# Waits for small loads moved in the lead-in, and the last steps' pieces placed anew

## The diff under test

- ScalarE waits for the convolution's taps only where it first uses them (in the first key's tap), not ahead of all steps; VectorE scales them in step (-1, 3).
- VectorE splits the router's weights in step (-1, 2), ahead of the low half of the second half of the tokens.
- TensorE's router waits for each half of the tokens separately; the first half's logits go to another bank.
- The second part (the first query, first half) is taken and multiplied by the cosine in step (-1, 2) between the first hidden units, not in step (-1, 3).
- In the tail, output tiles 2 and 3 both stand in step 56, the hidden unit of step 58 stands behind its scores and value transposes, and VectorE makes the low half of an output ahead of the deferred hidden unit and of the adds.

```diff
@@ -211,7 +211,7 @@
         h_ps = [bank("h_ps0"), bank("h_ps1")]
         y_banks = [y_ps, h_ps[0], h_ps[1], y_ps]
         xt_ps = [part_ps, s_ps, o_ps, wo_ps]
-        lt_ps = [o_ps, wo_ps]
+        lt_ps = [s_ps, wo_ps]
 
 
         x_in = [sem(f"x_in{n}") for n in range(X_LOADS)]
@@ -283,9 +283,8 @@
 
         LAST = EXPERTS - 1
         TAIL = {55: [None, None, ("y", LAST, 0), ("y", LAST, 1)],
-                56: [None, None, None, ("y", LAST, 2)],
-                57: [None, None, ("y", LAST, 3), None],
-                58: [("h", 2, LAST, 1, 0), None, None, None],
+                56: [None, None, ("y", LAST, 2), ("y", LAST, 3)],
+                58: [None, ("h", 2, LAST, 1, 0), None, None],
                 59: [None, None, ("h", 2, LAST, 1, 1), None],
                 60: [None, None, ("h", 2, LAST, 1, 2), None],
                 61: [None, None, ("h", 2, LAST, 1, 3), None],
@@ -346,6 +345,9 @@
 
         def halves_of(layer):
             return (h1_hi, h1_lo) if layer == 1 else (h2_hi, h2_lo)
+
+        def taken_early(g, i):
+            return (g, i) == (-1, 3)
 
         def lead_in(g):
             return is_number(g) and g < 0
@@ -496,8 +498,8 @@
             def router():
 
                 pe.wait_ge(rwlo_done, 1)
-                pe.wait_ge(xlo_done, KC * HALVES)
                 for half in range(HALVES):
+                    pe.wait_ge(xlo_done, KC * (half + 1))
                     toks = slice(half * HALF, (half + 1) * HALF)
                     terms = [(a, b, k) for k in range(KC) for a, b in ((rw_hi, xn_hi), (rw_hi, xn_lo), (rw_lo, xn_hi))]
                     for n, (a, b, k) in enumerate(terms):
@@ -772,7 +774,6 @@
             act.wait_ge(zeroed, 3)
             for slot in (Q0_SLOT, Q1_SLOT, V_SLOT):
                 high_weights("wa", 0, slot)
-            act.wait_ge(taps_in, 32)
 
             def take(g, p):
 
@@ -844,6 +845,7 @@
 
                 half = PARTS[p][1]
                 if is_number(g) and g == 0 and half == 0:
+                    act.wait_ge(taps_in, 32)
                     act.wait_ge(taps_scaled, 1)
                 nc.scalar.activation(tap[:, :], k_raw[:, 1 + half * HALF:1 + (half + 1) * HALF], ACT.Copy,
                                      scale=conv[:, bass.ds(2 * g + 1, 1)]).then_inc(tap_done, 1)
@@ -870,7 +872,7 @@
                 if keys:
                     key_tap_waits(kg, kp)
                 pg, p = issued_before(g, i, 1)
-                if part_exists(pg):
+                if part_exists(pg) and not taken_early(g, i):
                     take(pg, p)
                 if not alone(*step_before(g, i)):
                     for unit in deferred(g, i):
@@ -908,12 +910,13 @@
                     high_values(g, 1)
                 if units[1]:
                     tanh(units[1])
+                if lead_in(g) and i == 2:
+                    high_x(1)
+                    take(0, 1)
                 if unit_exists(u2):
                     exponentials(i2, u2)
                 if units[1]:
                     high_unit(units[1])
-                if lead_in(g) and i == 2:
-                    high_x(1)
                 if units[2]:
                     tanh(units[2])
                 if units[2] and alone(g, i):
@@ -982,11 +985,13 @@
             moments(1)
             variances(1)
 
-            dve.wait_ge(rw_in, 16)
-            nc.vector.tensor_copy(rw_hi[:, :, :], rw_raw[:, :, :]).then_inc(rwhi_done, 1)
-            dve.wait_ge(rwhi_done, 1)
-            nc.vector.tensor_tensor(rw_lo[:, :, :], rw_raw[:, :, :], rw_hi[:, :, :].bitcast(F32),
-                                    ALU.subtract).then_inc(rwlo_done, 1)
+            def split_router():
+
+                dve.wait_ge(rw_in, 16)
+                nc.vector.tensor_copy(rw_hi[:, :, :], rw_raw[:, :, :]).then_inc(rwhi_done, 1)
+                dve.wait_ge(rwhi_done, 1)
+                nc.vector.tensor_tensor(rw_lo[:, :, :], rw_raw[:, :, :], rw_hi[:, :, :].bitcast(F32),
+                                        ALU.subtract).then_inc(rwlo_done, 1)
 
             def glink(ins):
 
@@ -1002,9 +1007,11 @@
                 nc.vector.tensor_tensor(expl[:, :, :], raw, lmax[:, :].unsqueeze(2).to_broadcast([P, TILES, EXPERTS]),
                                         ALU.subtract).then_inc(shifted, 2)
 
-            dve.wait_ge(taps_in, 32)
-            nc.vector.tensor_scalar(conv[:, 0:2 * KV_HEADS], conv[:, 0:2 * KV_HEADS], -SCALE, None,
-                                    ALU.mult).then_inc(taps_scaled, 1)
+            def scale_taps():
+
+                dve.wait_ge(taps_in, 32)
+                nc.vector.tensor_scalar(conv[:, 0:2 * KV_HEADS], conv[:, 0:2 * KV_HEADS], -SCALE, None,
+                                        ALU.mult).then_inc(taps_scaled, 1)
 
 
             pairs = "p t (i j) -> p t i j"
@@ -1182,23 +1189,27 @@
 
                 pg, p = issued_before(g, i, 1)
                 rotated = part_exists(pg) and PARTS[p][0] != V_SLOT
-                if rotated:
+                if rotated and not taken_early(g, i):
                     by_cos(pg, p)
-                if alone(*step_before(g, i)):
-                    for unit in deferred(g, i):
-                        low_unit(unit)
                 if lead_in(g) and i == 2:
                     normalise(1)
+                if lead_in(g) and i == 3:
+                    scale_taps()
                 _, i1, u1 = unit_at(g, i, -2)
                 if unit_exists(u1):
                     high_out(i1, u1)
+                if alone(*step_before(g, i)):
+                    if unit_exists(u1):
+                        low_out(i1, u1)
+                    for unit in deferred(g, i):
+                        low_unit(unit)
                 _, i3, u3 = unit_at(g, i, -3)
                 if unit_exists(u3):
                     add_out(g, i, i3, u3)
                 ga, ia, ua = unit_at(g, i, -1)
                 if unit_exists(ua) and ua >= LAST_PROBS:
                     low_probs(ia, ua)
-                if unit_exists(u1):
+                if unit_exists(u1) and not alone(*step_before(g, i)):
                     low_out(i1, u1)
                 if not alone(*step_before(g, i)):
                     for unit in deferred(g, i):
@@ -1219,7 +1230,9 @@
                     low_values(g, 1)
                 piece(1)
                 if lead_in(g) and i == 2:
+                    split_router()
                     low_x(1)
+                    by_cos(0, 1)
                 g0, i0, u0 = unit_at(g, i, 0)
                 if unit_exists(u2):
                     reciprocals(i2, u2)
```

## The computation

```python
xn = _layernorm(x, axis=-1)
x = x + attn(xn, ...) + ffn(xn, ...)
# attn: 16 query heads, 8 key/value heads, head size 128
qkv = hidden @ W_pack
q = _rope(q, cos, sin); k = _rope(k, cos, sin)
k = _causal_conv2(k, conv_k); v = _causal_conv2(v, conv_v)   # 2 taps per head
scores = einsum('bqhd,bkhd->bhqk', q, k) / sqrt(128)         # causal, window 128
out = softmax(scores) @ v;  out = out @ W_o
# ffn: 8 experts, top 4, inner size 512
gates = normalised top-4 of softmax(x @ router_w)
h1 = silu(x @ w1[e]); h2 = silu(h1 @ w2[e]); out += gates[:, e] * (h2 @ w3[e])
```

## Where the time went without the edit

| what | before |
|---|---|
| median of 3 runs | 642.41 us (641.46 to 642.69) |
| the profiled execution | 642.44 us, span 640.6 us |
| TensorE (PE) busy | 622.5 us, 97% of the span |
| VectorE (DVE) busy | 481.7 us, 75% |
| GpSimd (POOL) busy | 475.7 us, 74% |
| ScalarE (ACT) busy | 418.6 us, 65% |
| chain that ended last | PE 83%, DVE 7%, ACT 4%, issue 4%, DMA 1% |

### One profiled run, no edit

One profiled execution on the slowest core, in us unless ns is written; L12 is line 12 of the kernel. 1 busy time (PEld: TensorE's weight loads), 2 busy tenths in 40 slices (PEclk: granted clock), 3 DMA queues, 4 the chain that ended last, 5 costly groups with the idle time before them and its releaser, 6 DMA issues.

```text
span 640.6 us, 11224 instructions
## 1 busy us (share of the span) xinstructions
PE 622.5 (97%) x3704; PEld 547.5 (85%) x3704; DVE 481.7 (75%) x905; ACT 418.6 (65%) x954; POOL 475.7 (74%) x396
## 2 busy tenths in 40 slices
PE   8799999999999999999999999999999999998896
PEld 6477888898989889898898989889898988987886
DVE  6878587885888768786778758877787867888765
ACT  4766786666767666766767666776667667676550
POOL 3685879777897878868698678978778786976540
PEclk9999999999999999999999999999999999999999
DMA  7420111102021111101111020110212000000001
GB/s 257 145 99 1 50 34 67 34 1 66 19 65 34 32 53 62 38 2 43 42 67 33 2 67 17 67 33 2 73 32 77 3 1 18 1 1 1 9 18 42
DMA packets 23481, 27.33 MB, mean 43 GB/s; under 512 B 1920, under 2 KB 16768, under 8 KB 23424
## 3 DMA queue, kind: packets, MB, share of 16 engines
q1 hardware_dynamic: 23424, 26.60, 12.9%
HBM read 25.55 MB, written 1.05 MB: 42 GB/s over the span
## 4 chain that ended last, share of the span: by engine, by line
PE 83%; DVE 7%; ACT 4%; issue 4%; DMA 1%; SPq 1%; POOL 0%; DVEq 0%; ACTq 0%
PE h_ps L629 13%; PE h_ps L631 12%; PE h_ps L630 12%; PE part_ps L535 12%; PE wo_ps L602 6%; PE h_ps L663 6%; PE o_ps L587 6%; PE y_ps L663 6%; PE s_ps L550 2%; PE s_ps L549 2%; PE s_ps L548 2%; PE pt_ps L572 2%; DVE unit_sb L1152 1%; DMA conv<-in_L_attn_conv_v 1%; PE pt_ps L559 1%
## 5 line engine op out<-in xcount | busy, mean ns | idle before, releaser
L1152 DVE SCALAR_TENSOR_TENSOR unit_sb<-unit_sb,h_ps 128x512 f32<-128x512 f32 x128 | 87.5, 684 | 93.6 <-ACT unit_sb L856 93.6
L863 ACT CAST h_hi<-unit_sb 128x512 fp32r<-128x512 f32 x128 | 79.7, 622 | 63.1 <-DVE unit_sb L1152 61.6
L1326 POOL TENSOR_TENSOR h_lo<-unit_sb,h_hi 128x512 fp32r<-128x512 f32 x64 | 87.1, 1360 | 44.5 <-ACT h_hi L863 44.5
L629 PE MATMUL h_ps<-h_hi,w_hi 128*128 128x512 f32 x256 | 101.4, 396 | 0.8 <-POOL w_lo L1270 0.8
L630 PE MATMUL h_ps<-h_lo,w_hi 128*128 128x512 f32 x256 | 100.5, 392 | 0.0
L827 ACT ACTIVATE st<-st,low 128x128 f32<-128x128 f32 x128 | 50.4, 396 | 76.6 <-DVE low L1076 76.6
L631 PE MATMUL h_ps<-h_hi,w_lo 128*128 128x512 f32 x256 | 100.3, 392 | 0.0
L1318 POOL TENSOR_TENSOR pt_lo<-pt,pt_hi 128x512 fp32r<-128x512 f32 (+1 forms) x62 | 79.5, 1282 | 25.7 <-ACT pt_hi L835 25.7
L1270 POOL TENSOR_TENSOR w_lo<-w_raw,w_hi 128x512 fp32r<-128x512 f32 x62 | 93.3, 1519 | 4.0 <-ACT w_hi L750 3.5
L856 ACT ACTIVATE unit_sb<-h_ps 128x512 f32<-128x512 f32 x128 | 76.2, 595 | 30.7 <-PE h_ps L631 29.3
L1294 POOL TENSOR_TENSOR rot_sin<-swapped,sin_sb 128x512 f32<-128x512 f32 x48 | 62.4, 1301 | 32.4 <-ACT swapped L793 30.7
(11 more groups left out here) (149 smaller groups left out, 1850.6 us busy)
## 6 DMA issues: line engine op xcount, KB each, us to landing
w_raw<-in_L_ffn_w SPq DMA_DIRECT2D x16, 512.0 KB, 3.4
w_raw<-in_L_ffn_w SPq DMA_DIRECT2D x8, 1024.0 KB, 5.2
wa_raw<-in_L_attn_W_pack SPq DMA_DIRECT2D x16, 128.0 KB, 2.6
wa_raw<-in_L_attn_W_pack SPq DMA_DIRECT2D x8, 256.0 KB, 2.7
wo_raw<-in_L_attn_W_o SPq DMA_DIRECT2D x8, 256.0 KB, 2.6
acc<-in_L_attn_hidden SPq DMA_DIRECT2D x4, 256.0 KB, 4.0
out<-acc SPq DMA_DIRECT2D x8, 128.0 KB, 1.7
cos_sb<-in_cos SPq DMA_DIRECT2D x2, 256.0 KB, 7.2
```

The costliest lines, as they stand in the source:

```text
L629: nc.tensor.matmul(o, w_hi[:, k, cols], x_hi[:, k, toks], start=k == 0, stop=False)
L863: nc.scalar.copy(halves_of(layer)[0][:, c, :], unit_sb[:, c % 2, :]).then_inc(hhi_done, 1)
L1152: nc.vector.scalar_tensor_tensor(unit_sb[:, c % 2, :], unit_sb[:, c % 2, :], 1.0, h_ps[c % 2][:, :], ALU.add, ALU.mult).then_inc(silu_done, 1)
L1326: nc.gpsimd.tensor_tensor(lo[:, c, :], unit_sb[:, c % 2, :], hi[:, c, :].bitcast(F32), ALU.subtract).then_inc(hlo_done[0], 1)
```

## Timing with the edit

The edit hardly moved the run time (-0.38%).

| what | before | after |
|---|---|---|
| median of 10 executions, same chip | 641.97 us (640.10 to 642.69) | 638.70 us (637.67 to 642.65) |
| ratio | | 0.9962, 95% interval 0.9945 to 0.9979 |
| the profiled execution | 642.44 us, span 640.6 us, mean granted clock 0.997 | 642.65 us, span 640.8 us, mean granted clock 0.991 |
| TensorE busy in it | 622.5 us | 624.7 us |

By the ratio the kernel is faster by 2.4 us, with an interval of 1.3 to 3.5 us. That is the distance of the two averages (641.85 and 639.41 us); the medians lie 3.3 us apart, as four of the ten executions after lie 1.3 to 4.0 us above their median. The profiled execution of the changed kernel is the slowest of its ten: its span is as long as that of before, and its TensorE is busy for 2.2 us more, though it runs the same number of matmuls.

The account below looks back on a forecast made before the run. The prediction took TensorE, busy 97% of the span, to bound the kernel. Lead-in 1.0, step 58 0.1 and end 0.6 us sum to 1.7 us of 642.4, so 640.7 us, range 638.8 to 642.7.

Parts of the forecast that it names:

- its largest term: Lead-in, the kernel's start: at most 1.6 us gained, counted as 1.0 us.
- a term that it had put near zero: Tail, around step 58: one TensorE wait exchanged for another, counted as 0.1 us gained.
- TensorE bounds the kernel, and only its idle time can be won: Whole kernel: TensorE busy 97% of the span, so gains only where it idles, at the two ends.
- The three waits in the lead-in close: Lead-in: TensorE's waits for the first rotation, router and third projection (1.05, 0.88, 0.88 us) all close, 2.8 us.
- the wait for GpSimd's weight splits takes most of it back: Lead-in: GpSimd's second-layer split starts only about 1.6 us earlier, so TensorE waits longer there; at most 1.6 us gained.
- The lead-in is worth 1.0 us: Lead-in: 1.6 us at most, counted as 1.0 us since a longer idle can drop the clock.
- 1.7 us given back: Lead-in: the new wait of over 2 us drops the clock, which gives back 1.7 us.
- Step 58 gains 0.1 us: Tail: hidden unit fills the 1.82 us wait, but TensorE idles some 2.6 us before the value transposes; 0.1 us gained.
- The end gains 0.6 us by VectorE's order: Kernel's end: low output half first on VectorE removes a 0.44 us wait and about as little earlier; 0.6 us together.
- The way to the other side: Lead-in and step 58: both new waits drop the clock, costing 1.7 and 1 us, about 643.8 us; slower 0.11.

Follow-up runs that it names:

- the old order under the new table: Only the tail's new placement of output tiles and hidden unit, VectorE's order unchanged, against the kernel before: 639.52 us, ratio 0.9968 (0.9956 to 0.9980).

## Review

### Why the time came out near the prediction, and which steps of it were wrong

The prediction gave 640.7 us from a base of 642.4 us, a gain of 1.7 us, with a range of 638.8 to 642.7 us. The median was 638.70 us, 0.1 us under that range; against the kernel before, run side by side, the gain was 2.4 us (1.3 to 3.5), which from the base of 642.4 us makes 640.0 us, inside the range. That the sum came out near is luck: its largest term measured nothing, and a term that it had put near zero carries the result.

**The main cause of the measured outcome is the tail.** With the tail changed alone the kernel was 2.7 us faster (1.8 to 3.6), with the lead-in changed alone it was not faster (ratio 1.0007, 0.9994 to 1.0020), and the whole change gave 2.4 us (1.3 to 3.5). In the traces the tail's gain has three parts: 1.5 us because TensorE's clock no longer falls to half there (the stretch from unit 58's scores to step 60's hidden unit took 26.08 us before, and 24.56 us at full clock with the old order and its 1.82 us wait filled by matmuls that nobody reads), 0.7 us because waits there are filled (23.8 us with the new order), and 0.6 us at the end because VectorE makes the low half of an output first. Each of these is read from single executions; over many, the first part stands only as often as the old tail loses its clock.

**TensorE bounds the kernel, and only its idle time can be won: right.** It is 97% busy before and after, and nearly all that was won in the traces came from idle time or from the lower clock behind it.

**The three waits in the lead-in close (1.05 us for the first rotation, 0.88 us each ahead of the router and the third projection), and the wait for GpSimd's weight splits takes most of it back: right as a mechanism.** All three waits are gone from the changed kernel's timeline, and a new wait of 1.73 us opened ahead of the last split. The last split released TensorE at 32.43 us, 1.3 us sooner than in the one execution that the forecast was made from, where 1.6 us was forecast. In four other executions of the old lead-in it released TensorE at 32.95 to 33.39 us, so against them the gain is 0.5 to 1.0 us. The first of the three waits was none to 0.60 us long in these four, so about half or more of its 1.05 us was that one execution's own.

**The lead-in is worth 1.0 us: wrong, it measured about nothing.** Two things are in place of it. First, the base was one execution in which the convolution's taps landed late (ScalarE waited for them until 14.45 us, in four other executions of the old lead-in until 13.32 to 14.12 us). With the clock held in the new lead-in by matmuls that nobody reads, TensorE started the sixth part's projection at 50.03 us, against 50.59 to 51.02 us in those four: 0.6 to 1.0 us. Second, the clock: with the lead-in alone changed, the mean clocks were 0.989 to 0.996, against 0.994 to 0.999 before, and one trace shows 0.52 of full speed from 20 to 23 us. In the profiled execution of the changed kernel the clock was 0.50 from 33 to 41 us, and TensorE started the same projection at 54.40 us instead of 50.03 us: 4.4 us lost in one execution. The forecast named this as a risk, and the size it gave, 1.7 us given back, was too small for that execution. The small gain and the lost clock came out about even over many executions: seven of the ten executions of the changed kernel had a mean clock of 0.997 or less, against one of six with the tail changed alone and one of six with the lead-in's waits filled.

**Step 58 gains 0.1 us, since one wait is exchanged for another: wrong, and the largest error.** The new wait is there, 1.67 us ahead of the value transposes where 2.6 us was forecast, and the clock did not fall behind it in any of the four traces of the new table. The forecast had read the clock of 0.50 behind the old wait and yet gave its return no term; the traces put it at 1.5 us. It also missed the longest wait of all, 2.06 us ahead of the projection of step 56, some 15 us ahead of the wait that it had read. Tile 2 now fills 1.4 us of it. With the two tiles moved alone the kernel was 1.5 us faster (1.0 to 2.1), although unit 58's transposes still waited 1.80 us, and eight of 12 executions kept a mean clock of 0.999 or more, against two of the 23 of the kernel before beside them. So it is the filled wait of step 56, more than the exchange in step 58, that goes with the kept clock. Of 41 executions of the kernel before, eight had 0.998 or more and took 640.6 us on average, the other 33 took 642.1 us: executions that lose the clock are 1.5 us longer. Where each of them lost it is not known.

**The end gains 0.6 us by VectorE's order: right in size.** From step 60's hidden unit to TensorE's last matmul 23.79 us passed before, 23.78 us with the old order under the new table, 23.17 us with the new order. The 0.44 us wait that the forecast named is gone; the 0.71 us wait ahead of it was only split in two (0.43 and 0.28 us).

**The way to the other side, both new waits dropping the clock to 643.8 us: half of it was seen.** Its own terms, 1.7 and 1 us on top of 640.7 us, add up to 643.4 us. The clock fell behind the new wait in the lead-in of the one profiled execution of the changed kernel (642.65 us), and behind the new wait of step 58 in none of the traces.

What stays open: why the clock falls behind one wait in one execution and behind another in the next. Filling only the wait of step 58 in the old kernel did not stop it (ratio 0.9997, mean clocks 0.994 to 0.997 in eight of 12 executions); the 2.06 us wait of step 56 was left in it, and filling that one alone with matmuls that nobody reads was not run.

### What to carry to other kernels

Read TensorE's waits over the whole span first, longest first, and only then the stretch that seems to matter; here the longest wait stood two steps ahead of the one that was read, and the moved piece filled it. In a kernel that is 97% busy on TensorE, price an idle gap with what the clock may take behind it: here executions that lost the clock were 1.5 us longer, and 33 of 41 lost it. And take the size of a wait for a load from more than one execution, and a falling clock from the mean granted clock of many.

### What the runs showed of the hardware

The granted clock fell to 0.50, so to 1.2 GHz, though no single wait of TensorE was longer than 2.1 us. In the kernel before it fell behind a wait of 1.82 us and had stayed at 1.00 behind one of 2.06 us some 15 us earlier; with the lead-in changed alone it fell behind that wait of 2.06 us and stayed at 1.00 behind the later one, there 1.50 us; in the changed kernel it fell behind one of 1.73 us. The same order of instructions kept a mean clock of 0.998 or more in 8 of 41 executions and lost it in 33. The page "TensorE: Matmul & The Clock Gate" of the Trainium skill says under "What's actually happening" that the array's clock is gated by a monitor that looks at how busy it has been and does not start anew with a kernel, so that the same kernel starts with a different number of slow matmuls in one execution and the next. Here it is the mean clock of the whole kernel that differs, 0.993 to 0.999 for one kernel, which is in line with it.

Filling the two gaps in the lead-in of the changed kernel with matmuls that nobody reads went with a mean clock of 0.997 to 1.000 in six executions, against 0.991 to 1.000 in ten without them. Filling one of the two long gaps in the old tail, the 1.82 us of 1.82 and 2.06 us, left it at 0.994 to 0.999 in 12.
